# A gated scan and an RWKV-style feed-forward on 8 cores: the first sixteen work units reordered, their x and first weights loaded in f32

## The chip, the cores and the metric

The kernel runs on 8 cores of one Trainium2 chip. Each core computes one batch element of 4096 positions by 1024 channels, and the cores exchange nothing. The time is device microseconds of the slowest core. Before the change it is 733.23 us, the median of three runs (731.3, 733.23 and 734.04).

## The reference

```python
g = x @ Wg + bg ; v = x @ Wv + bv ; d = x @ Wd + bd          # x: [8, 4096, 1024], W: [1024, 1024]
a = 0.001 + 0.998 * sigmoid(d)
h[s] = a[s] * h[s-1] + sigmoid(g[s]) * tanh(v[s])             # linear scan over the 4096 positions
y1 = layernorm(x + h)                                         # over the 1024 channels
xr = mu_r*y1 + (1-mu_r)*y1[s-1] ; xk = mu_k*y1 + (1-mu_k)*y1[s-1]
out = layernorm(y1 + sigmoid(xr @ W_r) * (square(relu(xk @ W_k)) @ W_v))
```

## The kernel before, in words

Channels lie on the 128 partitions in 8 blocks (NB), positions on the free axis in 8 tiles (T) of 512 (N). The first part, up to about 373 us, works through 64 units (t, k), tile by tile, block by block (UNITS, L23). A unit is what `trio` (L731) issues on TensorE: three groups of 8 matmuls (weights g, v and d of output block k, over 8 input blocks) into three PSUM banks; two sets of three banks alternate. ScalarE empties them (`evac`: sigmoid, tanh, sigmoid; L396, L399, L402), VectorE multiplies (`product`, L545), GpSimd turns d into the decay (`affine`, L305), VectorE scans (`scan`, L557), and GpSimd keeps the last column as carry and adds the residual x (`z_add`, L312 and L319). Nothing plans at run time: every engine walks the same slots s = 0, 1, 2, ... in its own instruction order, and semaphores join them. An instruction that waits holds back all that stands behind it on its engine. Tables such as STAT_AT, SQ_AT and SUM_AT say in which slot a tile's statistics, squares and pair sums come. The second part, three products per tile in 64 more slots, isn't touched.

How the work starts: TensorE runs 36 matmuls on zeros (L728). SP loads tile 0 of x in f32, eight blocks of 256 KB (L221), and VectorE casts each to bf16 (L533). Unit 0 takes the input block as its outermost loop (L735), so it can begin with the first block; all other units take the group outermost. The weights of block k (three f32 pieces of 512 KB in memory) are cast by the DMA itself, issued by GpSimd (`load_wa`, L292): block 0 at once, blocks 1 to 3 after the fifth block of x has landed (L299), blocks 4 to 7 behind slots 0, 1, 3 and 4. The bf16 x of the later tiles comes the same way in two halves (`load_x`, L286), and the residual x of tiles 1 to 7 comes once more in f32 on SP's queue (`load_res`, L224). Tile 0's residual is its f32 x, which stays in y1a.

Buffers: z0 and z1 hold a tile's scan by turns until its normalized tile is stored. wrb, wkb and wob (second-part weights) are filled from slot 20 on (W_AT, L72).

Of the kernel before, what the change touches and what calls it, by code (L numbers as in the profile page):

```python
# [12 lines left out]
NB = 8  # L13
# [8 lines left out]

UNITS = [(t, k) for t in range(T) for k in range(NB)]  # L23
UIDX = {tk: u for u, tk in enumerate(UNITS)}
# [20 lines left out]
for t in range(T):  # L45
    at = STAT_AT[t]
    free = STAT_AT[t - 1] + 1 if t else 0
    squares = (at - 8, at - 6, at - 3, at - 3)
    for k in range(4):
        SUM_AT.setdefault(max(free, UIDX[(t, 4 + k)] + 1), []).append((t, k))  # L50
        SQ_AT.setdefault(squares[k], []).append((t, k))
        if t < LAST:
            SUM_AT.setdefault(NU + 8 * t + 8, []).append((T + t, k))
            SQ_AT.setdefault(NU + 8 * t + (7, 8, 9, 9)[k], []).append((T + t, k))
    ADD1_AT[at - 3] = t
    ADD2_AT[at - 2] = t
# [17 lines left out]

ZUSE = {t: (t % 2, t // 2 + 1) for t in range(T)}


def build_nc():
# [15 lines left out]
    with es:  # L94
# [43 lines left out]
        s_const, s_bpk = sem("const"), sem("bpk_in")  # L138
        s_wa = [[sem(f"w{g}{k}_in") for g in "gvd"] for k in range(NB)]
        s_xf = [sem(f"xf{k}_in") for k in range(NB)]  # L140
        s_xc = sem("x0_cast")
# [3 lines left out]
        s_st = [[sem(f"z{i}_out{h}") for h in range(2)] for i in range(2)]  # L145
        s_y1 = [sem(f"y1_{k}_in") for k in range(NB)]
# [17 lines left out]
        zqb = zq[:, :].bitcast(BF16)  # L164
        xf = y1a[:, 0:NB * N]
        y1buf = [y1a, z0]
        xk = [xra, xbf[1]]
# [9 lines left out]
        def zcols(q, lo, hi):  # L177
            if q >= T:
                return rb[(q - T) % 2][:, lo * N:hi * N]
            return (z0, z1)[ZUSE[q][0]][:, lo * N:hi * N]  # L180

# [37 lines left out]
        def _(sp):  # L219
            for k in range(NB):  # L220
                sp.dma_start(out=blk(xf, k), in_=xt[0, k // 4][:, (k % 4) * N:(k % 4 + 1) * N]).then_inc(s_xf[k], 16)  # L221
            sp.dma_start(out=bpk[:, :], in_=bpk_d).then_inc(s_bpk, 16)

            def load_res(u):  # L224
                t, k = UNITS[u]
                sp.wait_ge(s_z, u - 3 if u >= 12 else u - 7)
                sp.dma_start(out=ring(xres, u, 4), in_=xt[t, k // 4][:, (k % 4) * N:(k % 4 + 1) * N]).then_inc(s_xres[u % 4], 16)

            def load_y1(t, k):
                b, n = ZUSE[t]  # L230
                sp.wait_ge(s_st[b][k // 4], 16 * n)
                if t == 0:
                    sp.wait_ge(s_zero, 1)
                    sp.dma_start(out=y1now(0, k), in_=y1d3[:, k, 0:N]).then_inc(s_y1[k], 16)
                    return
                b, n = ZUSE[t - 1]
                sp.wait_ge(s_st[b][k // 4], 16 * n)
                if t == 1:
                    sp.wait_ge(s_st[0][0], 16 * ZUSE[6][1])
                    sp.wait_ge(s_st[0][1], 16 * ZUSE[6][1])  # L240
# [14 lines left out]
            for s in range(END):  # L255
                if 8 <= s + 3 < NU:
# [28 lines left out]
        def _(g):  # L285
# [22 lines left out]
            def z_add(u):  # L308
# [4 lines left out]
                g.wait_ge(s_car, u + 1)  # L313
                if t == 0:
                    residual = blk(xf, k)
                else:
                    g.wait_ge(s_xres[u % 4], 16 * (u // 4 - 1))
                    residual = ring(xres, u, 4)
# [17 lines left out]
            for s in range(END):  # L336
# [13 lines left out]
                if s in (2, 6, 9, 17, 25, 33, 41):  # L350
                    t = {2: 1, 6: 2, 9: 3, 17: 4, 25: 5, 33: 6, 41: 7}[s]
                    load_x(t, 0)
                    load_x(t, 1)
                if s == 12:
                    g.wait_ge(s_z, 8)
                    g.memset(bass.AP(y1a, 0, [[NB * (N + 1), 128], [N + 1, NB]]), 0.0).then_inc(s_zero, 1)
                if s in W_AT:
                    of, c = W_AT[s]
                    cols_c = slice(c * 2048, (c + 1) * 2048)
                    if of == 0:  # L360
                        g.dma_start(out=wrb[:, cols_c].rearrange("p (k n) -> p k n", k=2), in_=wr_d[2 * c:2 * c + 2].rearrange("k p n -> p k n")).then_inc(s_wr, 16)
# [164 lines left out]
        def _(v):  # L526
# [3 lines left out]
            v.memset(eps[:, :], EPS).then_inc(s_const, 1)  # L530
            for k in range(NB):
                v.wait_ge(s_xf[k], 16)
                v.tensor_copy(out=blk(xbf[0], k), in_=blk(xf, k)).then_inc(s_xc, 1)  # L533
            v.wait_ge(s_bpk, 16)
# [13 lines left out]
            def scan(u):  # L548
# [74 lines left out]

            for s in range(END):
                if s in ADD1_AT and s < NU + 8:
# [99 lines left out]
        def _(p):  # L725
            p.wait_ge(s_const, 4)

            for _ in range(36):  # L728
                p.matmul(out=psm[:, :], lhsT=ones[:, :], rhs=zs[:, 0:N], start=True, stop=True)

            def trio(u):  # L731
                t, k = UNITS[u]
                b = 3 * (u % 2)
                if u == 0:
                    for kc in range(NB):  # L735
                        p.wait_ge(s_xc, kc + 1)
                        for gi, w in enumerate((wgb, wvb, wdb)):
                            if kc == 0:
                                p.wait_ge(s_wa[0][gi], 16)
                            mm = p.matmul(out=bank[gi][:, :], lhsT=wt(w, 0, kc), rhs=blk(xin[0], kc),  # L740
                                          start=(kc == 0), stop=(kc == NB - 1))
# [3 lines left out]
                if t >= 1 and k == 0:  # L745
                    p.wait_ge(s_xbf[t % 3], 32 * (t // 3 + (t % 3 != 0)))
                for gi, (w, freed) in enumerate(((wgb, s_sg), (wvb, s_xs), (wdb, s_sd))):
                    if t == 0:
                        p.wait_ge(s_wa[k][gi], 16)
# [133 lines left out]
```

## Time and profile before

| | us |
|---|---|
| median of three runs | 733.23 |
| the profiled execution: time | 730.88 |
| its span on the slowest core, core 3 | 729.3 |
| its span on the fastest core, core 4 | 721.1 |
| TensorE busy in the span (3271 matmuls) | 699.4 |
| VectorE, ScalarE, GpSimd busy | 498.9, 440.4, 375.6 |

The profile shows one execution on its slowest core, in microseconds from the span's start; the time of the execution is a little longer than the span. A matmul's own row is longer than the distance to the next one, since matmuls are pipelined: what a group costs is the distance between the starts of two groups. A transfer's issue is shown on the engine that issues it; that it has landed shows only where somebody waited for it.

### The profile page before, as it was taken

What the parts mean: (1) busy time and instruction counts of PE and PEld (TensorE: products, weight loads), DVE (VectorE), ACT (ScalarE), POOL (GpSimd) and SP (SyncE); (2) the same over time, 40 slices, a digit from 0 to 9 for tenths busy, and PEclk for the clock granted to TensorE, in tenths of its full rate; (3) what the DMA queues carried; (4) which work ended last, traced back from release to release, by engine and by line L of the source; (5) the groups of instructions that cost most, each with busy time, mean ns of one, the idle gap of its engine ahead of it and who ended that gap; (6) DMA issues with size and microseconds to landing.
All of it is one profiled execution on the core that took longest, in us unless ns stands there. A gap on an engine that the chain in (4) does not pass through costs nothing.

```text
span 729.3 us, 11808 instructions; the slowest of 8 cores (721.1 to 729.3 us)
## 1 busy us (share of the span) xinstructions
PE 699.4 (96%) x3271; PEld 320.8 (44%) x3271; DVE 498.9 (68%) x493; ACT 440.4 (60%) x664; POOL 375.6 (51%) x380
## 2 busy tenths in 40 slices
PE   7976999999999999999999999999999999999993
PEld 2322444444444444444444444444444444444472
DVE  2222568677596867978986948587685848768467
ACT  0432464565646456585759597694859769485753
POOL 2553858677685877768680432516052251605232
PEclk9998999999999999999999999999999999999997
DMA  7996355547688688647223150604114060411123
GB/s 160 149 147 123 58 115 157 108 99 183 135 192 169 134 171 221 189 78 191 58 102 132 57 175 1 231 1 165 67 58 175 1 232 1 165 67 58 59 116 116
DMA packets 39951, 87.84 MB, mean 120 GB/s; under 512 B 3536, under 2 KB 5584, under 8 KB 38096
## 3 DMA queue, kind: packets, MB, share of 16 engines
q1 hardware_dynamic: 31152, 67.17, 30.0%
q0 software_dynamic: 8736, 19.93, 16.4%
q8 instruction: 28, 0.46, 0.2%
q14 instruction: 35, 0.29, 0.1%
HBM read 73.45 MB, written 33.55 MB: 147 GB/s over the span
## 4 chain that ended last, share of the span: by engine, by line
PE 89%; DMA 6%; DVE 1%; issue 1%; POOL 1%; ACT 1%; DVEq 0%; SPq 0%; ACTq 0%; POOLq 0%
PE b L777 43%; PE b L753 43%; DMA wgb<-wg 3%; DMA wvb<-wv 2%; DMA y1a<-xt 2%; PE psm L786 2%; PE b L811 1%; PE psq L788 0%; DVEq L94 0%; POOL z L319 0%; DVE r L678 0%; SPq L221 0%; ACT zq L414 0%; DVE r L668 0%; DVE acc L587 0%
## 5 line engine op out<-in xcount | busy, mean ns | idle before, releaser
L557 DVE TENSOR_TENSOR_SCAN z<-aa,carry,sg 128x512 f32<-128x512 f32 x64 | 89.3, 1395 | 60.2 <-POOL carry L312 40.7
L319 POOL TENSOR_TENSOR z<-z,xres 128x512 f32<-128x512 f32 x56 | 112.4, 2008 | 11.8 <-POOL carry L312 11.8
L753 PE MATMUL b<-xbf,wgb 128*128 128x512 bf16 x376 | 90.5, 384 | 10.2 <-DMA wgb<-wg 10.2
L777 PE MATMUL b<-kab,wob 128*128 128x512 bf16 x448 | 97.8, 379 | 0.0
L334 POOL TENSOR_TENSOR r<-r,y1a 128x512 f32<-128x512 f32 x32 | 37.1, 1182 | 110.9 <-DVE r L622 110.9
L753 PE MATMUL b<-xbf,wvb 128*128 128x512 bf16 x376 | 89.4, 381 | 2.8 <-DMA wvb<-wv 2.8
L753 PE MATMUL b<-xbf,wdb 128*128 128x512 bf16 x376 | 89.9, 382 | 0.2
L305 POOL TENSOR_SCALAR aa<-aa 128x512 f32<-128x512 f32 x64 | 44.3, 692 | 83.8 <-ACT aa L402 81.6
L435 ACT ACTIVATE rl<-b 128x512 f32<-128x512 f32 x64 | 37.9, 594 | 74.3 <-PE b L777 70.0
L402 ACT ACTIVATE aa<-b,bpk_s 128x512 f32<-128x512 f32 x64 | 44.0, 688 | 51.1 <-PE b L753 51.1
L545 DVE TENSOR_TENSOR sg<-sg,b 128x512 f32<-128x512 f32 x64 | 43.4, 678 | 41.4 <-ACT b L399 41.4
L334 POOL TENSOR_TENSOR r<-r,z 128x512 f32<-128x512 f32 x24 | 27.8, 1182 | 83.5 <-DVE r L622 83.5
L399 ACT ACTIVATE b<-b,bpk_s 128x512 f32<-128x512 f32 x64 | 42.3, 660 | 43.5 <-PE b L753 43.5
L777 PEld LDWEIGHTS b<-kab,wob 128*128 128x128 bf16 x448 | 43.8, 98 | 52.9
L396 ACT ACTIVATE sg<-b,bpk_s 128x512 f32<-128x512 f32 x64 | 44.0, 687 | 38.2 <-PE b L753 35.8
L753 PEld LDWEIGHTS b<-xbf,wgb 128*128 128x128 bf16 x376 | 36.9, 99 | 56.2 <-issue 13.2
L753 PEld LDWEIGHTS b<-xbf,wvb 128*128 128x128 bf16 x376 | 36.8, 98 | 48.1 <-issue 4.5
L753 PEld LDWEIGHTS b<-xbf,wdb 128*128 128x128 bf16 x376 | 36.8, 98 | 46.4 <-issue 3.7
L777 PE MATMUL b<-xbf,wrb 128*128 128x512 bf16 x256 | 56.6, 379 | 0.0
L777 PE MATMUL b<-xrb,wrb 128*128 128x512 bf16 x256 | 56.6, 379 | 0.0
L777 PE MATMUL b<-xra,wkb 128*128 128x512 bf16 x256 | 55.9, 379 | 0.0
L777 PE MATMUL b<-xbf,wkb 128*128 128x512 bf16 x256 | 55.9, 379 | 0.0
(105 smaller groups left out, 1169.5 us busy)
## 6 DMA issues: line engine op xcount, KB each, us to landing
y1d<-z SPq DMA_DIRECT2D x16, 1024.0 KB, 5.8
xres<-xt SPq DMA_DIRECT2D x56, 256.0 KB, 5.1
yt<-r SPq DMA_DIRECT2D x14, 1024.0 KB, 4.6
z<-y1d SPq DMA_DIRECT2D x32, 256.5 KB, 4.9
y1a<-y1d SPq DMA_DIRECT2D x24, 256.5 KB, 6.0
xbf<-xt POOLq DMA_DIRECT2D x10, 512.0 KB, 10.2
y1a<-xt SPq DMA_DIRECT2D x8, 256.0 KB, 10.8
wgb<-wg POOLq DMA_DIRECT2D x8, 256.0 KB, 13.6
```

Of the source, the lines that this page charges most:

```text
L305: g.tensor_scalar(out=ring(aa, u, 2), in0=ring(aa, u, 2), scalar1=0.998, scalar2=0.001, op0=ALU.mult, op1=ALU.add).then_inc(s_aff, 1)
L319: g.tensor_tensor(out=zb, in0=zb, in1=residual, op=ALU.add).then_inc(s_z, 1)
L334: g.tensor_tensor(out=zb, in0=zb, in1=y1now(t, k), op=ALU.add).then_inc(s_res, 1)
L396: a.activation(out=ring(sg, u, 2), in_=bank[b][:, :], func=AF.Sigmoid, bias=bpk[:, k:k + 1]).then_inc(s_sg, 1)
L399: a.activation(out=bank[b + 1][:, :], in_=bank[b + 1][:, :], func=AF.Tanh, bias=bpk[:, 8 + k:9 + k]).then_inc(s_tv, 1)
L402: a.activation(out=ring(aa, u, 2), in_=bank[b + 2][:, :], func=AF.Sigmoid, bias=bpk[:, 16 + k:17 + k]).then_inc(s_sd, 1)
L435: a.activation(out=ring(rl, n, 2), in_=bank[gidx % 6][:, :], func=AF.Relu).then_inc(s_rl, 1)
L545: v.tensor_tensor(out=ring(sg, u, 2), in0=ring(sg, u, 2), in1=bank[b + 1][:, :], op=ALU.mult).then_inc(s_xs, 1)
L557: v.tensor_tensor_scan(out=zcols(t, k, k + 1), data0=ring(aa, u, 2), data1=ring(sg, u, 2), initial=carry[:, k:k + 1], op0=ALU.mult, op1=AL ...
L753: mm = p.matmul(out=bank[b + gi][:, :], lhsT=wt(w, k, kc), rhs=blk(xin[t % 3], kc), start=(kc == 0), stop=(kc == NB - 1))
L777: mm = p.matmul(out=bank[gidx % 6][:, :], lhsT=wt(w, k, kc), rhs=blk(rhs, kc), start=(kc == 0), stop=(kc == NB - 1))
L786: p.matmul(out=psm[:, :], lhsT=ones[:, :], rhs=blk(zs, k), start=(k == 0), stop=(k == 3))
```

## The change

The units of tile 1 are placed between those of tile 0: (0,0), (0,1), (1,0), (1,1), (0,2), (1,2), (0,3) to (0,7), (1,3) to (1,7), then as before. Units (0,0) and (1,0) both take the input block outermost. Both tiles' x is loaded by SP in f32 and cast by VectorE, and serves as residual too (`load_x(1)` and tile 1's `load_res` are gone). Weight blocks 0 (in six halves) and 1 (in three pieces) are loaded in f32 by ScalarE's queue and cast by VectorE. SP's second x waits for the v piece of block 1, ScalarE's block 1 for the sixth x block, GpSimd's blocks 2 and 3 for the fifth x block of tile 1. The f32 pieces lie in wrb, wob and wkb, tile 2's scan in y1a. The matmuls on zeros are 16 ahead and two behind each of the first six input blocks of unit 0.

```diff
-UNITS = [(t, k) for t in range(T) for k in range(NB)]
+UNITS = [(0, 0), (0, 1), (1, 0), (1, 1), (0, 2), (1, 2), (0, 3), (0, 4), (0, 5), (0, 6), (0, 7),
+         (1, 3), (1, 4), (1, 5), (1, 6), (1, 7)]
+UNITS += [(t, k) for t in range(2, T) for k in range(NB)]
-STAT_AT = {t: 8 * t + 11 for t in range(T)}
+STAT_AT = {0: 14, 1: 20}
+STAT_AT.update({t: 8 * t + 11 for t in range(2, T)})
...
 # SP
+            load_first(0)                      # eight DMAs of 256 KB, xt[t] to xf[t]
+            sp.wait_ge(s_wf1[1], 16)
+            load_first(1)
...
 # GpSimd
-            load_wa(0)
-            g.wait_ge(s_xf[4], 16)
-            for k in range(1, 4):
-                load_wa(k)
+            g.wait_ge(s_xf[1][4], 16)
+            load_wa(2)
+            load_wa(3)
...
-                if s in (0, 1, 3, 4):
-                    load_wa({0: 4, 1: 5, 3: 6, 4: 7}[s])
+                if s < 4:
+                    load_wa(4 + s)
...
 # ScalarE
+            a.dma_start(out=bpk[:, :], in_=bpk_d).then_inc(s_bpk, 16)
+            for h in range(2):
+                for gi, w in enumerate((wg_d, wv_d, wd_d)):
+                    a.dma_start(out=blk(wf, 3 * h + gi), in_=w[0][:, h * N:(h + 1) * N]).then_inc(s_wf[h][gi], 16)
+            a.wait_ge(s_xf[0][5], 16)
+            for gi, w in enumerate((wg_d, wv_d, wd_d)):
+                a.dma_start(out=wf1[:, gi * 1024:(gi + 1) * 1024], in_=w[1]).then_inc(s_wf1[gi], 16)
...
 # VectorE, in place of the loop's slots 0 and 1
+            cast_x(0, 0)
+            for gi in range(3): cast_w(gi, 0)
+            for k in range(1, 4): cast_x(0, k)
+            for gi in range(3): cast_w(gi, 1)
+            for k in range(4, NB): cast_x(0, k)
...
+            cast_w1(0)
+            product(0)
+            cast_w1(1)
+            cast_w1(2)
+            scan(0)
+            cast_x(1, 0)
+            cast_x(1, 1)
+            product(1)
+            cast_x(1, 2)
+            cast_x(1, 3)
+            scan(1)
+            for k in range(4, NB):
+                cast_x(1, k)
...
 # TensorE
-            for _ in range(36):
+            for _ in range(16):
...
-                if u == 0:
+                if k == 0 and t < 2:           # input block outermost; t == 0 waits for s_wc too
...
+                        if t == 0 and kc < 6:
+                            for _ in range(2):
+                                p.matmul(out=psm[:, :], lhsT=ones[:, :], rhs=zs[:, 0:N], start=True, stop=True)
```

## Rows read from the trace of the kernel before

**Rows 1.** Spans and granted TensorE clock of the slowest and the fastest core
```profile
core 3: 729.3 us, clock 0.983
...
core 4: 721.1 us, clock 0.990
```

**Rows 2.** Chain of waits on core 3: start us, us, what
```profile
2.91 12.10 DMA y1a<-xt
...
17.85 12.39 DMA wvb<-wv
...
43.30 19.68 DMA wgb<-wg
...
63.22 33.03 PE b L753 x144
...
97.33 41.44 PE b L753 x192
```

**Rows 3.** Stretches of core 3: engines' busy us (instructions), clock, DMA share, GB/s
```profile
0.00:5.00 5.00, 2.95 (x8) 1.03 (x9) 0.68 (x4) 0.00 (x0) 2.03 (x7) 1.00 0.32 31
5.00:10.00 5.00, 5.00 (x24) 2.25 (x23) 0.85 (x2) 0.00 (x0) 0.00 (x0) 1.00 1.00 185
10.00:15.00 5.00, 2.27 (x11) 0.81 (x9) 0.85 (x2) 0.00 (x0) 0.00 (x0) 1.00 1.08 272
...
60.00:65.00 5.00, 1.78 (x5) 0.70 (x6) 0.00 (x0) 0.00 (x0) 1.30 (x2) 0.50 1.07 204
```

**Rows 4.** TensorE in order of time, core 3: start, us, line, what, [idle before]
```profile
21.39 1.89 PE L753 MATMUL b<-xbf,wgb 128*128 128x512 bf16 x8
...
63.22 3.57 PE L753 MATMUL b<-xbf,wgb 128*128 128x512 bf16 x8 [7.25 <-DMA wgb<-wg]
66.58 2.04 PE L753 MATMUL b<-xbf,wvb 128*128 128x512 bf16 x8
68.46 1.89 PE L753 MATMUL b<-xbf,wdb 128*128 128x512 bf16 x8
70.18 1.89 PE L753 MATMUL b<-xbf,wgb 128*128 128x512 bf16 x8
```

**Rows 5.** DMA rate in 40 slices of 10 to 20 us, core 3
```profile
GB/s 270 270 279 262 262 262 279 254 262 270 262 262 270 262 262 254 287 246 295 377 377 418 410 343 206 86 5 0 0 0 0 0 41 25 172 172 131 131 172 188
```

**Rows 6.** SP, VectorE, ScalarE and GpSimd in order of time, core 3
```profile
1.06 5.47 SPq L221 DMA_DIRECT2D y1a<-xt  x8
...
15.55 0.60 POOL L294 DMA_DIRECT2D wgb<-wg  x1 [12.18 <-DMA y1a<-xt]
...
16.14 0.68 POOL L295 DMA_DIRECT2D wvb<-wv  x1
16.27 0.43 DVE L533 CAST xbf<-y1a 128x512 bf16<-128x512 f32 x1 [0.24 <-DMA y1a<-xt]
...
17.08 0.52 DVE L533 CAST xbf<-y1a 128x512 bf16<-128x512 f32 x1 [0.38 <-DMA y1a<-xt]
...
17.85 0.56 POOL L295 DMA_DIRECT2D wvb<-wv  x1
...
21.20 1.28 ACT L396 ACT_TABLE_LOAD   x1 [21.20 <-PE b L740]
...
23.84 0.69 DVE L545 TENSOR_TENSOR sg<-sg,b 128x512 f32<-128x512 f32 x1 [6.17 <-ACT b L399]
...
24.53 0.61 POOL L305 TENSOR_SCALAR aa<-aa 128x512 f32<-128x512 f32 x1 [4.01 <-ACT aa L402]
...
25.31 1.28 DVE L557 TENSOR_TENSOR_SCAN z<-aa,carry,sg 128x512 f32<-128x512 f32 x1 [0.78 <-POOL aa L305]
```

**Rows 7.** DMA issues by line: KB each, median us to landing, whole span
```profile
y1a<-xt SPq DMA_DIRECT2D x8, 256.0 KB, 10.8
wgb<-wg POOLq DMA_DIRECT2D x8, 256.0 KB, 13.6
wvb<-wv POOLq DMA_DIRECT2D x8, 256.0 KB, 14.4
```

**Rows 8.** The tile xres: time from issue to landing over its 56 transfers
```profile
DMA to landing us min/median/max: 3.0/5.1/11.2
```

**Rows 9.** GpSimd pair sums between 80 and 90 us, core 3
```profile
80.27 2.08 POOL L328 TENSOR_TENSOR zs<-z 128x512 bf16<-128x512 f32 x1
...
85.78 1.27 POOL L328 TENSOR_TENSOR zs<-z 128x512 bf16<-128x512 f32 x1
```

More of the change, by code:

```diff
@@ L72 @@
 W_AT = {20 + 3 * i: (i // 4, i % 4) for i in range(12)}
-ZUSE = {t: (t % 2, t // 2 + 1) for t in range(T)}
+ZUSE = {0: (0, 1), 1: (1, 1), 2: (2, 1), 3: (0, 2), 4: (1, 2), 5: (0, 3), 6: (1, 3), 7: (0, 4)}
 def build_nc():
@@ L138, in build_nc @@
         s_const, s_bpk = sem("const"), sem("bpk_in")
-        s_wa = [[sem(f"w{g}{k}_in") for g in "gvd"] for k in range(NB)]
-        s_xf = [sem(f"xf{k}_in") for k in range(NB)]
-        s_xc = sem("x0_cast")
+        s_wa = {k: [sem(f"w{g}{k}_in") for g in "gvd"] for k in range(2, NB)}
+        s_xf = [[sem(f"xf{t}_{k}_in") for k in range(NB)] for t in range(2)]
+        s_wf = [[sem(f"wf{h}_{g}_in") for g in "gvd"] for h in range(2)]
+        s_wf1 = [sem(f"wone_{g}_in") for g in "gvd"]
+        s_xc, s_wc = [sem("x0_cast"), sem("x1_cast")], sem("w_cast")
         s_wr, s_wk, s_wo = sem("wr_in"), sem("wk_in"), sem("wo_in")
@@ L144, in build_nc @@
         s_xres = [sem(f"xres{i}_in") for i in range(4)]
-        s_st = [[sem(f"z{i}_out{h}") for h in range(2)] for i in range(2)]
+        s_st = [[sem(f"z{i}_out{h}") for h in range(2)] for i in range(3)]
         s_y1 = [sem(f"y1_{k}_in") for k in range(NB)]
@@ L164, in build_nc @@
         zqb = zq[:, :].bitcast(BF16)
-        xf = y1a[:, 0:NB * N]
-        y1buf = [y1a, z0]
+        xf = [y1a[:, 0:NB * N], wrb[:, :].bitcast(F32)]
+        wf = wob[:, :].bitcast(F32)
+        wf1 = wkb[:, :].bitcast(F32)
+        y1buf = [y1a, z1]
         xk = [xra, xbf[1]]
@@ L179, in zcols @@
                 return rb[(q - T) % 2][:, lo * N:hi * N]
-            return (z0, z1)[ZUSE[q][0]][:, lo * N:hi * N]
+            return (z0, z1, y1a)[ZUSE[q][0]][:, lo * N:hi * N]
         def z3(q, h):
@@ L219, in _, with load_first @@
         def _(sp):
-            for k in range(NB):
-                sp.dma_start(out=blk(xf, k), in_=xt[0, k // 4][:, (k % 4) * N:(k % 4 + 1) * N]).then_inc(s_xf[k], 16)
-            sp.dma_start(out=bpk[:, :], in_=bpk_d).then_inc(s_bpk, 16)
+            def load_first(t):
+                for k in range(NB):
+                    sp.dma_start(out=blk(xf[t], k),
+                                 in_=xt[t, k // 4][:, (k % 4) * N:(k % 4 + 1) * N]).then_inc(s_xf[t][k], 16)
+            load_first(0)
+            sp.wait_ge(s_wf1[1], 16)
+            load_first(1)
             def load_res(u):
                 t, k = UNITS[u]
-                sp.wait_ge(s_z, u - 3 if u >= 12 else u - 7)
+                sp.wait_ge(s_z, u - 3 if u >= 20 else u - 7)
                 sp.dma_start(out=ring(xres, u, 4), in_=xt[t, k // 4][:, (k % 4) * N:(k % 4 + 1) * N]).then_inc(s_xres[u % 4], 16)
@@ L238, in load_y1 @@
                 if t == 1:
-                    sp.wait_ge(s_st[0][0], 16 * ZUSE[6][1])
-                    sp.wait_ge(s_st[0][1], 16 * ZUSE[6][1])
+                    sp.wait_ge(s_st[1][0], 16 * ZUSE[6][1])
+                    sp.wait_ge(s_st[1][1], 16 * ZUSE[6][1])
                 else:
@@ L313, in z_add @@
                 g.wait_ge(s_car, u + 1)
-                if t == 0:
-                    residual = blk(xf, k)
+                if t < 2:
+                    residual = blk(xf[t], k)
                 else:
-                    g.wait_ge(s_xres[u % 4], 16 * (u // 4 - 1))
+                    g.wait_ge(s_xres[u % 4], 16 * (u // 4 - 3))
                     residual = ring(xres, u, 4)
@@ L347, in _ @@
                     pair_sum(q, k)
-                if s in (0, 1, 3, 4):
-                    load_wa({0: 4, 1: 5, 3: 6, 4: 7}[s])
-                if s in (2, 6, 9, 17, 25, 33, 41):
-                    t = {2: 1, 6: 2, 9: 3, 17: 4, 25: 5, 33: 6, 41: 7}[s]
+                if s < 4:
+                    load_wa(4 + s)
+                if s in (5, 12, 17, 25, 33, 41):
+                    t = {5: 2, 12: 3, 17: 4, 25: 5, 33: 6, 41: 7}[s]
                     load_x(t, 0)
                     load_x(t, 1)
-                if s == 12:
-                    g.wait_ge(s_z, 8)
+                if s == 40:
+                    g.wait_ge(s_st[2][0], 16)
+                    g.wait_ge(s_st[2][1], 16)
                     g.memset(bass.AP(y1a, 0, [[NB * (N + 1), 128], [N + 1, NB]]), 0.0).then_inc(s_zero, 1)
@@ L360, in _ @@
                     if of == 0:
+                        if c == 0:
+                            g.wait_ge(s_z, UIDX[(1, NB - 1)] + 1)
                         g.dma_start(out=wrb[:, cols_c].rearrange("p (k n) -> p k n", k=2), in_=wr_d[2 * c:2 * c + 2].rearrange("k p n -> p k n")).then_inc(s_wr, 16)
                     elif of == 1:
+                        if c == 0:
+                            g.wait_ge(s_wc, 6)
                         g.dma_start(out=wob[:, cols_c].rearrange("p (k n) -> p k n", k=2), in_=wo_d[2 * c:2 * c + 2].rearrange("k p n -> p k n")).then_inc(s_wo, 16)
                     else:
+                        if c == 0:
+                            g.wait_ge(s_wc, 9)
                         g.dma_start(out=wkb[:, cols_c].rearrange("p (k n) -> p k n", k=2), in_=wk_d[2 * c:2 * c + 2].rearrange("k p n -> p k n")).then_inc(s_wk, 16)
@@ L530, in _, with cast_x, cast_w, cast_w1 @@
             v.memset(eps[:, :], EPS).then_inc(s_const, 1)
-            for k in range(NB):
-                v.wait_ge(s_xf[k], 16)
-                v.tensor_copy(out=blk(xbf[0], k), in_=blk(xf, k)).then_inc(s_xc, 1)
+            def cast_x(t, k):
+                v.wait_ge(s_xf[t][k], 16)
+                v.tensor_copy(out=blk(xbf[t], k), in_=blk(xf[t], k)).then_inc(s_xc[t], 1)
+            def cast_w(gi, h):
+                w = (wgb, wvb, wdb)[gi]
+                v.wait_ge(s_wf[h][gi], 16)
+                v.tensor_copy(out=w[:, h * N:(h + 1) * N], in_=blk(wf, 3 * h + gi)).then_inc(s_wc, 1)
+            def cast_w1(gi):
+                w = (wgb, wvb, wdb)[gi]
+                v.wait_ge(s_wf1[gi], 16)
+                v.tensor_copy(out=w[:, 1024:2048], in_=wf1[:, gi * 1024:(gi + 1) * 1024]).then_inc(s_wc, 1)
+            cast_x(0, 0)
+            for gi in range(3):
+                cast_w(gi, 0)
+            for k in range(1, 4):
+                cast_x(0, k)
+            for gi in range(3):
+                cast_w(gi, 1)
+            for k in range(4, NB):
+                cast_x(0, k)
             v.wait_ge(s_bpk, 16)
@@ L556, in scan @@
                     v.wait_ge(s_st[b][k // 4], 16 * (n - 1))
+                if t == 2 and k == 0:
+                    v.wait_ge(s_z, UIDX[(0, NB - 1)] + 1)
                 v.tensor_tensor_scan(out=zcols(t, k, k + 1), data0=ring(aa, u, 2), data1=ring(sg, u, 2),
@@ L622, in gated @@
                 v.tensor_tensor(out=zb, in0=zb, in1=bank[gidx % 6][:, :], op=ALU.mult).then_inc(s_om, 1)
-            for s in range(END):
+            cast_w1(0)
[9 more added lines that the diff above has]
+            scan(1)
+            for k in range(4, NB):
+                cast_x(1, k)
+            for s in range(2, END):
                 if s in ADD1_AT and s < NU + 8:
@@ L733, in trio @@
                 b = 3 * (u % 2)
-                if u == 0:
+                if k == 0 and t < 2:
                     for kc in range(NB):
[L736 to L740, printed above, removed]
+                        p.wait_ge(s_xc[t], kc + 1)
+                        for gi, (w, freed) in enumerate(((wgb, s_sg), (wvb, s_xs), (wdb, s_sd))):
+                            if t == 0 and kc % 4 == 0:
+                                p.wait_ge(s_wc, 3 * (kc // 4) + gi + 1)
+                            if t == 1 and kc == 0:
+                                p.wait_ge(freed, u - 1)
+                            mm = p.matmul(out=bank[b + gi][:, :], lhsT=wt(w, 0, kc), rhs=blk(xin[t], kc),
                                           start=(kc == 0), stop=(kc == NB - 1))
@@ L743, in trio @@
                                 mm.then_inc(s_trio, 1)
+                        if t == 0 and kc < 6:
+                            for _ in range(2):
+                                p.matmul(out=psm[:, :], lhsT=ones[:, :], rhs=zs[:, 0:N], start=True, stop=True)
                     return
-                if t >= 1 and k == 0:
-                    p.wait_ge(s_xbf[t % 3], 32 * (t // 3 + (t % 3 != 0)))
+                if t >= 2 and k == 0:
+                    p.wait_ge(s_xbf[t % 3], 32 * (t // 3 + (t % 3 == 2)))
                 for gi, (w, freed) in enumerate(((wgb, s_sg), (wvb, s_xs), (wdb, s_sd))):
-                    if t == 0:
+                    if t == 0 and k == 1:
+                        p.wait_ge(s_wc, 6 + gi + 1)
+                    elif t == 0:
                         p.wait_ge(s_wa[k][gi], 16)
```

4 lines of the change are left out of this document (2 added, 2 removed).

## The prediction

> **What bounds the kernel now.** I read the cores first: the slowest has 729.3 us, the fastest 721.1, at clocks of 0.983 and 0.990 [rows 1]. Something differs between cores by 8 us that is not the steady work. Next the chain of waits [rows 2]: from 63.22 us on it is matmul upon matmul, 41.44 us for 192, that is 0.216 us each and 5.18 us for a unit of 24; TensorE alone sets the pace there. Before that the chain is made of transfers: x for 12.10 us, then weights for 12.39 and 19.68. So only the first 63 us can be won, and the reader should see there that at 63.22 just six units are done (144 matmuls, 31.1 us of work at that pace). The stretches say why [rows 3]: from 5 us on the DMA engines are full (share 1.00, 1.08, 1.07 at 60 to 65). Each unit of tile 0 wants a fresh 1.57 MB of f32 weights and gives only 5.18 us of work for it. The TensorE rows [rows 4] give the reference point: unit 6 starts at 63.22 after 7.25 us without work, its first eight matmuls take 3.36 us to the next group's start, later eight 1.72; unit 7 starts at 70.18. What follows unit 7's start takes 729.3 - 70.18 = 659.1 us. I count everything to that point.
>
> **The change, part by part.** It makes each early weight block serve two units, so after the first four units the weights have twice the time; and it removes 2.1 MB of residual loads and 2.1 MB of cast loads of tile 1 for 2.1 MB in f32. From unit 3 on I find nothing that TensorE waits for (below). The question is when unit 2, (1,0), the first of tile 1, ends; call it E. Then come units 3 to 6, 4 x 5.18 = 20.7 us, and the 659.1: span = E + 679.8.
>
> E follows from a chain of transfers that wait for each other, with one order of instructions in it that costs a stall:
>
> 1. Sixth block of x, tile 0. Before, x and weight block 0 (2.10 + 1.57 = 3.67 MB of f32) were all in when the last cast could start at 17.08 [rows 6], with full DMA engines from 5 us on. The same bytes now come by SP and ScalarE. If both queues share, the sixth x block is in with ScalarE's sixth piece, two blocks (0.52 MB) before the end. The best rate is read where only the f32 queue was left: 377 to 418 GB/s [rows 5], I use 390; 0.52 MB is 1.3 us, so 15.7 us if the total stays, 13.0 if it all ran at 390 from 5 us. I take 15.0.
> 2. Weight block 1. ScalarE issues its three pieces, about 0.5 us each (SP's eight took 5.47, 0.68 each, with a full queue) [rows 6]. What a transfer costs beside its bytes: the quickest 256 KB landed in 3.0 us [rows 8], 0.7 of it bytes at 390, so 2.3 fixed (from the median 5.1 it would be 4.4). The v piece is in at 15.0 + 0.5 + 2.3 + 1.05 MB/390 (2.7) = 20.5.
> 3. x of tile 1. SP wakes and issues; the fifth block lands at 20.5 + 0.2 + 2.3 + 1.31 MB/390 (3.4, as much as five issues at 0.68) = 26.4. Bounds of this time L: 22.4 (13.0, fixed cost 1.3) to 31.4 (15.7, fixed cost 4.4).
> 4. GpSimd. This is the stall. It waits for that fifth block before its first load, and `affine(0)` stands behind six loads. Its wait ended at about 15.05 and the first issue began at 15.55, loads take 0.53 to 0.68, say 0.56, affine 0.61 [rows 6]: 0.5 + 6 x 0.56 + 0.2 + 0.61 = 4.7. VectorE has `scan(0)` ahead of `cast_x(1, 0)`, and scan(0) waits for affine(0). So scan(0) can't start before S = L + 4.7 = 31.1, though x of tile 1 is landing from 23 on and unit 1 is done by about 27.
> 5. Unit 1 is not the limit: unit 0 ends near 19 to 21 (21.39 before), its sigmoid and tanh with the table load end 2.6 later, product(0) and two casts of 128x1024 (twice a 0.43) follow, 24.4; groups v and d of unit 1 then take 3.5: about 27 to 28, before 31.1.
> 6. Unit 2. scan 1.28 and a cast 0.43 [rows 6] bring the first block at S + 1.85. VectorE's order is then cast 1, product(1), casts 2 and 3, scan(1), casts 4 to 7: the fifth block is ready at S + 5.6, the last at S + 7. TensorE has stood some 4 us, and after such a pause the granted clock was 0.50 [rows 3], 1.2 GHz, with 0.42 us a matmul until 3.36 us were worked [rows 4]. Three input blocks at that price (3.8) and five at 0.65: E = S + 8.9 = 40.0; with the full clock throughout, S + 7.6.
>
> Sum: span 40.0 + 679.8 = 719.8; the execution was 1.58 longer than its span, so 721.4, against its own 730.88: 9.5 us faster. The median of the runs shown is 2.35 above that execution, and the cores differ by 8 us in just the stretch that changes, so I add next to nothing for it: **721.5 us**. With L's bounds (and the full clock at the low end) the same working gives 716 to 726.5.
>
> Edits that I cost at nothing. The nine weight casts and eight x casts on VectorE (0.43 per 512 columns) lie where it waits for transfers anyway; where they don't, they are in steps 5 and 6. The twelve matmuls on zeros in unit 0 (0.22 to 0.43 each) lie between arriving blocks; uncovered they cost up to 2.6 us in unit 0, and that is hidden by the gap before unit 2. Weight blocks 2 and 3 are issued from 26.9 on; before, block 1's first piece was issued at 15.55 and used at 21.39 [rows 4, 6], at most 5.8 us later. Block 2 is wanted at E + 5.2 = 45.2, block 3 at 55.5; even with the 14.4 of the median [rows 7] block 2 comes at 42 to 44. Block 7, behind slot 3 (about 51), is wanted at 81. The statistics of tile 1 put three pair sums into GpSimd's slot 15 where one stood per slot: 1.27 to 2.08 each [rows 9], up to 4.2 more in that slot, which delays affine(16) and scan(16). The sigmoid that waits for scan(16) is unit 18's, ten us later than unit 16's, so it is covered; if not, it costs up to 4 us once. Tile 2's scan in y1a waits for z_add of (0,7), five units before it; its store is out long before slot 40.
>
> **Two rules weighed.** The second queue for the same transfers: rows 3 show the 16 DMA engines full at 185 and 272 GB/s while both an f32 and a casting queue fed them. The Trainium skill, "DMA: Bandwidth & Descriptors", section "Issuing engines are not separate DMA queues", says that transfers started by several engines share the same 16 DMA engines, so that a second queue saves only issue time. By that rule step 1 stays at its 15.7 and the time would be 722.2; by the f32-only rate of rows 5 with an earlier end it is the 721.5 or less.
>
> GpSimd's loads beside VectorE's casts: a load took 0.68 with a cast beside it and 0.56 without [rows 6]. The Trainium skill, "SBUF — State Buffer", section "SBUF: two separate sides", says that an f32 copy on VectorE can lock GpSimd out while it writes descriptors, so that such a load waits. In step 4 VectorE is itself waiting, so by the rule the six loads go at 0.56 as well; only block 4's three loads stand beside casts, by rule or row 0.4 us in all, ahead of affine(1) and scan(1), which the fifth cast then waits for.
>
> **The rivals.** *A, the transfers are quicker and the stall closes.* If x's sixth block is in at 11 and the fixed cost is 1.3, L is 19.2 and scan(0) waits for VectorE's own casts (24.4) instead; E is about 33, the time 714.5. For it: pure f32 traffic reached 418 [rows 5]. Against: before 5 us the engines moved only 31 GB/s [rows 3].
>
> *B, three transfers in series eat the gain (slower).* Before, loads waited for nothing but bytes; now block 1 waits for x, x of tile 1 for block 1, and GpSimd for x of tile 1. If each landing takes what it took under load (x 12.1 in the chain, weights 14.4, then 12.1 [rows 2, 7]) the times are 15.7, 30.6, 45; S is 49.5, E 58.4, the time 739.8. It decides from L = 35.9 on, where E is 49.5 and nothing is won. Against: those landings came with two dozen transfers queued ahead, here at most five.
>
> *C, a later unit waits.* Block 2 late by 2 us, or the pair sums of slot 15 uncovered by 4: 723.5 to 728. For it: transfers took up to 19.68 [rows 2] with several blocks in the queue. Against: the covers above.
>
> *D, the order alone gains nothing*, since the ramp is bound by all bytes, not by their order: then unit 7 would still start near 70 and the time be 731. Against: fewer bytes are needed by unit 6 (blocks 0 to 3, both x: 10.5 MB of source instead of blocks 0 to 6 and x, 13.1).
>
> **Chances.** Forecast (716 to 726.5) 0.66, A 0.13, B 0.04, C 0.12, D 0.05. What can be told from no change is 0.5%, 3.7 us: faster means below 729.6. Forecast, A and most of C are faster: 0.90; D, a part of C and a B that is only half as bad make no change: 0.07; slower 0.03. Range for 8 in 10: 714.5 to 727.5.
>
> **What would show it.** In the new trace: the chain before the steady stretch goes through x of tile 1, GpSimd's loads, affine(0), scan(0) and casts; TensorE is idle from about 27 to 33 with GpSimd's affine as what VectorE waited for; unit 7, (0,4), starts near 60.7 instead of 70.18, and no gap follows. Wrong, if unit 2 follows unit 1 without a gap (A), if the x of tile 1 lands after 33 (B), or if gaps stand between units 4 and 20 (C).

## The result: 0.3% faster where 1.6% was forecast

Over 13 runs of each the changed kernel takes 730.4 us and the kernel before 732.62; the ratio is 0.9971, 95% interval 0.996 to 0.9981. That is a small gain, within the 0.5% that I called no change, and 2.9 us above the top of my range. Two of the changed kernel's 13 runs took 804.66 and 820.23 us, with four cores at a lower granted clock, and the ratio leaves such runs of either kernel out. The profiled execution's slowest core is now core 2. The cores (us, mean granted clock; [rows 1] before):

```profile
core 0: 723.3 us, clock 0.988
core 1: 726.0 us, clock 0.984
core 2: 728.8 us, clock 0.979
core 3: 724.9 us, clock 0.981
core 4: 727.4 us, clock 0.983
core 5: 723.8 us, clock 0.984
core 6: 723.7 us, clock 0.981
core 7: 725.9 us, clock 0.985
```

These lines show something that I had not looked at. Of the cores 0 and 1, 2 and 3, 4 and 5, 6 and 7 one is ahead and one behind: in the 11 runs that the ratio counts, 42 of the 44 pairs have one core above the median of the eight and one below it. In the profiled execution of the kernel before, the cores ahead took 721.1 to 723.4 us and those behind 727.1 to 729.3; here they take 723.3 to 724.9 and 725.9 to 728.8. So in these two executions the gain is on the cores behind, which set the time, and there is none on the others.

The chain of waits of core 2 (start us, us, what; [rows 2] before):

```profile
6.59 11.94 DMA y1a<-xt
...
18.97 5.97 DMA wkb<-wv
...
26.95 6.94 DMA wrb<-xt
...
38.02 0.62 POOL aa L317
...
40.66 8.20 PE b L805 x24
48.86 62.16 PE b L823 x288
```

This is the chain that I had drawn, link by link: x of tile 0, the v piece of weight block 1, x of tile 1, GpSimd's affine, casts, unit (1,0), and from there matmul upon matmul. Only the times at its links are later. GpSimd's loads of blocks 2 and 3 stand in it between x of tile 1 and affine. The same place in order of time, core 2 (start, us, engine, line, what, [idle before, released by]):

```profile
34.52 0.75 POOL L307 DMA_DIRECT2D wgb<-wg  x1 [33.81 <-DMA wrb<-xt]
...
38.02 0.61 POOL L317 TENSOR_SCALAR aa<-aa 128x512 f32<-128x512 f32 x1
...
38.80 1.28 DVE L606 TENSOR_TENSOR_SCAN z<-aa,carry,sg 128x512 f32<-128x512 f32 x1 [9.77 <-POOL aa L317]
...
40.66 0.58 PE L805 MATMUL b<-xbf,wgb 128*128 128x512 bf16 x1 [6.78 <-DVE xbf L560]
...
48.70 1.89 PE L823 MATMUL b<-xbf,wgb 128*128 128x512 bf16 x8
```

The predicted stall is there: TensorE idle for 6.78 us, VectorE for 9.77 behind affine(0), and affine(0) behind six loads that wait for x. E, where unit (1,1) starts, is 48.70 where I had 40.0, and unit 7 starts at 69.42 where I had 60.7. Behind E 728.8 - 48.70 = 680.1 us follow; I had 679.8. Over the eight cores of this execution the rest is 679.7 to 680.1, so the whole error lies ahead of E, and rival C, a later unit that waits, falls.

The stretches of core 2 (engines' busy us with counts, clock, DMA share, GB/s; [rows 3] before) show at what rate the transfers went:

```profile
5.00:10.00 5.00, 2.36 (x10) 0.88 (x8) 0.43 (x1) 0.00 (x0) 0.00 (x0) 1.00 0.81 165
10.00:15.00 5.00, 0.96 (x2) 0.20 (x2) 0.85 (x2) 0.00 (x0) 0.00 (x0) 0.73 0.94 313
15.00:20.00 5.00, 4.37 (x13) 1.70 (x14) 2.29 (x6) 0.00 (x0) 0.00 (x0) 0.58 0.66 230
20.00:25.00 5.00, 5.00 (x25) 2.29 (x24) 2.54 (x7) 0.49 (x1) 0.00 (x0) 1.00 0.82 267
25.00:30.00 5.00, 3.00 (x14) 1.18 (x13) 1.89 (x3) 3.21 (x5) 0.00 (x0) 0.94 0.77 183
30.00:35.00 5.00, 3.88 (x12) 1.24 (x10) 0.00 (x0) 1.35 (x2) 0.48 (x1) 0.72 0.91 282
```

I had reckoned with 390 GB/s. No stretch reaches it: they move 165 to 313, with the DMA engines busy for 0.66 to 0.94 of the time and almost nothing but f32 loads under way. The rate inside 25 to 35 us, in 40 slices, core 2 ([rows 5] before, for 10 to 20 us):

```profile
GB/s 377 442 131 0 0 49 139 229 139 107 74 106 98 156 115 246 287 262 336 360 369 393 369 385 401 328 164 74 98 139 262 385 385 352 360 336 336 320 131 49
```

Two slices at the end of block 1's load show the rate that I used, 377 and 442; the third has 131. Then nothing for half a microsecond, then some 2.5 us at 49 to 229 GB/s, though the x loads had been issued from 25.01 on, and only then 246 to 401.

### The profile page after: what moved, and what is told of

It reads as the page before. It is cut to its first block, busy times and chain, and to the rows that moved or that the text cites. A ratio compares the mean times of both kernels' runs of the same rounds, so it can differ in the third digit from the quotient of the medians.

```text
span 728.8 us, 11820 instructions; the slowest of 8 cores (723.3 to 728.8 us)
## 1 busy us (share of the span) xinstructions
PE 698.5 (96%) x3263; PEld 320.9 (44%) x3263; DVE 503.7 (69%) x510; ACT 439.9 (60%) x664; POOL 373.4 (51%) x372
## 4 chain that ended last, share of the span: by engine, by line
PE 90%; DMA 3%; DVE 2%; issue 2%; SPq 1%; ACT 1%; POOL 1%; DVEq 0%; ACTq 0%; POOLq 0%
PE b L847 43%; PE b L823 42%; DMA y1a<-xt 2%; PE psm L856 2%; PE b L881 1%; PE b L805 1%; SPq L230 1%; DMA wrb<-xt 1%; DMA wkb<-wv 1%; PE psq L858 0%; ACT zq L440 0%; DVE acc L636 0%; DVE r L741 0%; DVE z L622 0%; DVEq L98 0%
## 5 line engine op out<-in xcount | busy, mean ns | idle before, releaser
L606 DVE TENSOR_TENSOR_SCAN z<-aa,carry,sg 128x512 f32<-128x512 f32 x56 | 78.0, 1392 | 64.2 <-POOL carry L324 36.4
L823 PE MATMUL b<-xbf,wvb 128*128 128x512 bf16 x368 | 87.8, 382 | 2.0 <-DVE wvb L570 2.0
L823 PE MATMUL b<-xbf,wdb 128*128 128x512 bf16 x368 | 87.8, 382 | 0.0
L823 PE MATMUL b<-xbf,wgb 128*128 128x512 bf16 x368 | 86.9, 379 | 0.0
L331 POOL TENSOR_TENSOR z<-z,xres 128x512 f32<-128x512 f32 x40 | 80.6, 2016 | 8.4 <-POOL carry L324 8.4
L317 POOL TENSOR_SCALAR aa<-aa 128x512 f32<-128x512 f32 x64 | 47.0, 735 | 67.2 <-ACT aa L428 64.5
```

What stands on the lines that cost most here:

```text
L317: g.tensor_scalar(out=ring(aa, u, 2), in0=ring(aa, u, 2), scalar1=0.998, scalar2=0.001, op0=ALU.mult, op1=ALU.add).then_inc(s_aff, 1)
L331: g.tensor_tensor(out=zb, in0=zb, in1=residual, op=ALU.add).then_inc(s_z, 1)
L823: mm = p.matmul(out=bank[b + gi][:, :], lhsT=wt(w, k, kc), rhs=blk(xin[t % 3], kc), start=(kc == 0), stop=(kc == NB - 1))
```

## The experiments

The time of each is the median of its runs, the ratio is to the kernel before, run on the same chip beside it. E is read on the slowest core of the profiled execution.

**1. affine(0) ahead of the wait, scan(1) behind the casts.**

```diff
 # GpSimd
+            affine(0)
             g.wait_ge(s_xf[1][4], 16)
             load_wa(2)
 ...
-                if s < NU:
+                if 0 < s < NU:
                     affine(s)
 # VectorE
-            scan(1)
             for k in range(4, NB):
                 cast_x(1, k)
+            scan(1)
```

> Theory (order on GpSimd): the first sixteen units run without a gap once unit (1,0) has ended, so time = E + 681.5, with E its end on the slowest core (48.7 in the changed kernel). With affine(0) ahead of the wait for x of tile 1, and scan(1) behind the last cast, unit (1,0) follows the landing of its x: last block at about 36, E = 37.5 to 38.5, time 719 to 720, some 10.5 us below the changed kernel. Rival (transfers): weight block 2, still issued only at 34.5, then comes too late for unit (0,2) at 43 and takes back half of it or more: 723 to 727, with a wait for wgb before the fifth unit.

723.49 us, ratio 0.9896 (0.988 to 0.9911): by the ratios 5.5 us below the changed kernel. Core 6, the slowest (three more lines of it stand at the end of the next section):

```profile
27.32 1.09 POOL L313 TENSOR_SCALAR aa<-aa 128x512 f32<-128x512 f32 x1 [26.62 <-ACT aa L429]
...
28.09 2.29 PE L824 MATMUL b<-xbf,wvb 128*128 128x512 bf16 x8 [2.00 <-DVE wvb L571]
...
28.89 1.26 DVE L607 TENSOR_TENSOR_SCAN z<-aa,carry,sg 128x512 f32<-128x512 f32 x1
...
38.40 1.89 PE L824 MATMUL b<-xbf,wgb 128*128 128x512 bf16 x8
```

E is 38.40, inside the 37.5 to 38.5 forecast, and the 6.78 us of idle TensorE are gone: from 28.09 on it has none before E. The time misses the forecast by 3.5 us because this core loses that much later: 721.7 - 38.40 = 683.3, with waits for the statistics (zqs, 2.5 us) and for a product (1.6 us) behind E. The time lies in the rival's range, but what the rival says doesn't happen: weight block 2 held up nothing.

**2. The loads don't wait for each other.**

```diff
 # SP
-            sp.wait_ge(s_wf1[1], 16)
 # ScalarE
-            a.wait_ge(s_xf[0][5], 16)
```

> SP's loads of tile 1 no longer wait for weight block 1, nor ScalarE's weight block 1 for x of tile 0; GpSimd's order is that of the changed kernel. Theory (waits in series cost empty DMA time): the DMA engines stay full, the fifth block of tile 1 lands at 27 to 28 instead of 33.9, E falls by 6 to 42 to 43, time 724 to 725. Rival (bytes and slow starts, not the waits): the same bytes share the engines, x of tile 0 and block 0 come later by what tile 1 and block 1 come earlier, the fifth block of tile 1 lands above 32 and the time stays within 2 us of the changed kernel.

728.78 us, ratio 0.9966 (0.9953 to 0.9979): not told apart from the changed kernel. Core 2, the slowest:

```profile
8.23 8.76 SPq L230 DMA_DIRECT2D wrb<-xt  x8
...
32.67 0.75 POOL L306 DMA_DIRECT2D wgb<-wg  x1 [31.97 <-DMA wrb<-xt]
```

Two stretches of core 6, whose E is the last of the eight (the columns are those of [rows 3]):

```profile
15.00:20.00 5.00, 4.97 (x18) 2.00 (x18) 1.31 (x4) 0.00 (x0) 0.00 (x0) 0.74 0.96 284
20.00:25.00 5.00, 1.94 (x9) 0.81 (x8) 1.86 (x5) 0.00 (x0) 0.00 (x0) 0.95 0.98 233
```

The loads of tile 1 are issued 17 us sooner (8.23 instead of 25.01) and its fifth block lands at 32.0 instead of 33.8. Unit (0,0) pays: it ends at 23.7 to 28.6 over the cores where it had ended at 23.2 to 25.4. The theory had one thing right: the DMA engines are now full (0.96 and 0.98 where core 2 of the changed kernel had 0.66 and 0.82). But full engines move 284 and 233 GB/s here, so on the slow cores the fifth block comes as late as the rival said. E does fall, to 45.49 on core 2 and to 47.11 at most, and the time doesn't follow it all the way, since core 2 loses 3 us behind E (728.5 - 45.49 = 683.0). On cores 0 and 4 GpSimd did start its loads at 27.3 and 28.0, but those cores don't set the time.

**3. Both edits together.**

> Both edits. Theory: the gains add up to what TensorE can use: unit (1,0) ends at 33 to 35, time 715 to 717. Rival (transfers): unit (0,0) and (0,1) come later since four loads share the engines from the start, and weight block 2 is wanted sooner than it lands; no better than the affine edit alone, 719 or more.

724.63 us, ratio 0.9906 (0.9887 to 0.9925), the same as the first edit alone. The rival holds: taking the waits away gains nothing beside the first edit.

**4. The bias load behind weight block 0.**

```diff
-            a.dma_start(out=bpk[:, :], in_=bpk_d).then_inc(s_bpk, 16)
             for h in range(2):
                 ...
+            a.dma_start(out=bpk[:, :], in_=bpk_d).then_inc(s_bpk, 16)
```

> Only the place of the small bias load differs: behind the six halves of weight block 0 on ScalarE's queue instead of ahead of them. Theory A (its 128 short rows at the queue's head hold up the first loads, which moved 1.0 MB in the first 10 us): the sixth x block lands 2 to 3 us earlier than 18.5 and the time falls by 2 to 3 us. Theory B (the slow start is that of two hardware queues or of cold memory, not of this load): no change within 1 us.

730.2 us, ratio 0.9989 (0.9979 to 1.0). No gain. ScalarE goes on behind the sixth x block at 16.3 to 19.1 us over the cores, where it went on at 16.1 to 19.0 in the changed kernel; theory A falls.

**5. On the first: block 1's casts ahead of product(0).**

```diff
             cast_w1(0)
-            product(0)
             cast_w1(1)
             cast_w1(2)
+            product(0)
```

> On the kernel with affine(0) ahead: the casts of the v and d pieces of weight block 1 stand ahead of product(0) on VectorE. There TensorE stood only once after unit (0,0), 2.0 us for the cast of the v piece, and then worked at the low clock for a while. Theory (TensorE's own chain now sets E): the gap closes, E falls by 2 to 3.5 us to about 35.5 on the slowest core, time 720.5 to 721.5. Rival (x of tile 1 sets E): its last cast starts at 33.8 to 36, unit (1,0) can't end more than 1 us earlier, time within 1 us of 723.5.

721.03 us, ratio 0.985 (0.9833 to 0.9867), in the theory's range. Core 2, the slowest:

```profile
24.89 1.89 PE L824 MATMUL b<-xbf,wgb 128*128 128x512 bf16 x8
26.61 1.89 PE L824 MATMUL b<-xbf,wvb 128*128 128x512 bf16 x8
28.34 1.89 PE L824 MATMUL b<-xbf,wdb 128*128 128x512 bf16 x8
30.66 0.38 PE L806 MATMUL b<-xbf,wgb 128*128 128x512 bf16 x1 [0.43 <-DVE xbf L561]
...
35.62 0.38 PE L806 MATMUL b<-xbf,wgb 128*128 128x512 bf16 x1 [2.08 <-DVE xbf L561]
```

Unit (0,1) runs without the 2.00 us gap and at the full clock (a group every 1.72 us). But E is not the 35.5 of the theory on this core: x of tile 1 now holds TensorE there (2.08), and E is 39.49. Over the eight cores E is 34.6 to 39.5, on average 1.3 us below experiment 1. So both theories have their part.

**6. On the fifth: no matmuls on zeros inside unit (0,0).**

```diff
-                        if t == 0 and kc < 6:
-                            for _ in range(2):
-                                p.matmul(out=psm[:, :], lhsT=ones[:, :], rhs=zs[:, 0:N], start=True, stop=True)
```

> On the kernel before this one: the twelve matmuls on zeros inside unit (0,0) are left out. Theory: they lie on TensorE's own chain from 15.6 on (0.43 each, up to 3.4 us), so unit (0,0) ends 2 to 3.5 us earlier and E goes with it as far as x of tile 1 lets it, time 718.5 to 720.5. Rival (they pay for themselves by the clock): without them TensorE stays at 1.2 GHz longer, unit (0,0) ends no earlier and the time is the same or worse.

719.14 us, ratio 0.9823 (0.9805 to 0.9841). Core 2, the slowest:

```profile
21.42 0.38 PE L806 MATMUL b<-xbf,wgb 128*128 128x512 bf16 x1 [2.09 <-DVE xbf L561]
25.69 1.89 PE L821 MATMUL b<-xbf,wgb 128*128 128x512 bf16 x8
...
31.64 0.38 PE L806 MATMUL b<-xbf,wgb 128*128 128x512 bf16 x1 [0.61 <-DVE xbf L561]
...
37.37 1.89 PE L821 MATMUL b<-xbf,wgb 128*128 128x512 bf16 x8
```

A further gain by the medians (1.9 us), but the intervals overlap, so it isn't clear of the noise. On this core unit (0,0) ends no sooner (25.69 against 24.89), as it waits for x of tile 0; on average over the cores it ends 1.0 us and E comes 0.7 us sooner. What TensorE waits for now is x of either tile. There is no sign that the zeros paid for themselves.

**7. On the changed kernel: weight block 0 by GpSimd's casting loads, as before.** ScalarE's six halves and VectorE's six casts are gone, `load_wa(0)` stands first on GpSimd.

> On the changed kernel: weight block 0 alone goes back to casting loads from GpSimd, as in the kernel before; ScalarE's queue then carries the biases and block 1. Theory (the first loads are slower on two hardware queues than on one beside GpSimd's): the sixth x block lands at 14.6 to 16 as before instead of 16 to 18.5, all the chain behind it moves by 2 us, E about 46.5, time 728 to 728.8. Rival (it is the bytes): the sixth block lands within 0.7 us of the changed kernel's and so does the time.

727.97 us, ratio 0.9946 (0.993 to 0.9961), just below the forecast; the interval just meets that of the changed kernel. Core 2, the slowest:

```profile
16.97 0.46 ACTq L408 DMA_DIRECT2D wkb<-wv  x1
...
32.71 0.53 POOL L307 DMA_DIRECT2D wgb<-wg  x1 [29.31 <-DMA wrb<-xt]
```

The sixth x block lets ScalarE go on at 16.6 on this core where it was 18.6 (on average over the cores 16.4 and 17.7), and GpSimd starts its loads 1.8 us sooner. So block 0 in f32 made x of tile 0 later by one to two microseconds, not sooner. The edit changes two things at once, though: the queue, and what is written. A casting load reads f32 and writes bf16, half the bytes, and the profile counts what is written; an f32 load writes all. In the kernel before, core 3, up to 17.1 us:

```profile
DMA packets 1728, 2.90 MB, mean 170 GB/s; under 512 B 320, under 2 KB 320, under 8 KB 1728
...
q0 software_dynamic: 432, 0.79, 24.9%
```

In the changed kernel, core 2, up to 18.6 us:

```profile
DMA packets 2099, 3.59 MB, mean 193 GB/s; under 512 B 356, under 2 KB 356, under 8 KB 2099
...
q10 hardware_dynamic: 994, 1.57, 29.6%
```

The queue of block 0 moves 1.57 MB instead of 0.79, and the mean rate of all queues is higher, not lower. Whether the second hardware queue or the 0.79 MB more makes x late was not separated.

**8. The new order of units alone**, with the kernel before's way of loading: blocks 0 and 1 and the bf16 x of tile 1 cast by GpSimd's loads, nothing cast on VectorE but x of tile 0, the f32 x of tile 1 behind it on SP as residual.

```diff
 # GpSimd
             load_wa(0)
             g.wait_ge(s_xf[0][4], 16)
             load_wa(1)
             load_x(1, 0)
             load_x(1, 1)
             load_wa(2)
             load_wa(3)
 # SP
             load_first(0)
             sp.dma_start(out=bpk[:, :], in_=bpk_d).then_inc(s_bpk, 16)
             sp.wait_ge(s_xbf[1], 32)
             load_first(1)
```

> The new order of units and statistics alone: weights and bf16 x of tile 1 by GpSimd's casting loads as in the kernel before (block 0; after the fifth x block, block 1, x of tile 1, blocks 2 and 3), no weight casts on VectorE, 36 matmuls on zeros ahead and none inside; tile 1's f32 x comes behind its bf16 x on SP's queue, as residual. Theory (the order is what wins, the f32 loads by a chain of waits what loses): block 1 lands by 25 as before, x of tile 1 by 31 to 32, E about 37, time 718 to 720. Rival (D of the prediction, bytes set the ramp whatever the order): E stays above 45 or weight blocks 2 to 4 come late, time 727 or more.

723.18 us, ratio 0.9877 (0.9858 to 0.9896): 9 us faster than the kernel before and 6.9 faster than the changed kernel, by the ratios. Core 1, the slowest:

```profile
32.02 3.57 PE L792 MATMUL b<-xbf,wgb 128*128 128x512 bf16 x8 [4.44 <-DMA xbf<-xt]
35.38 2.90 PE L792 MATMUL b<-xbf,wvb 128*128 128x512 bf16 x8
...
39.84 1.89 PE L792 MATMUL b<-xbf,wgb 128*128 128x512 bf16 x8
```

x of tile 1 lands at 32.0, at the forecast; E is 39.84, three microseconds late, since TensorE starts at the low clock (the first eight matmuls last 3.36 us to the next group, as in [rows 4], and the next eight 2.74, where a group at the full clock takes 1.72). No gap from weight blocks follows; behind E this core waits 2.1 us for the statistics (zqs) and 1.4 for a product. The order wins, and rival D falls.

**9. affine(0) moved, scan(1) left where it was.**

> Only affine(0) is moved ahead of GpSimd's wait; scan(1) stays ahead of VectorE's last four casts of tile 1. Theory: the same wait comes back one step later, since scan(1) waits for affine(1), which still stands behind nine loads that begin when the fifth block has landed (about 34 + 0.6 + 5.1 + 0.6 = 40 on the slowest core); the last four casts then end at 43, E is 44 to 45, time 725 to 726.5: less than half way to the 723.5 of both edits is not reached, 4 to 5 us below the changed kernel. Rival (only the first block's start counts): as good as both edits, 723 to 724.

729.54 us, ratio 0.998 (0.997 to 0.999): nothing gained over the changed kernel. My theory had the mechanism and a size too small by 3 us. Core 5, whose E is the last of the eight:

```profile
40.24 1.28 DVE L607 TENSOR_TENSOR_SCAN z<-aa,carry,sg 128x512 f32<-128x512 f32 x1 [6.40 <-POOL aa L313]
41.44 2.43 DVE L561 CAST xbf<-wrb 128x512 bf16<-128x512 f32 x4
...
43.01 0.59 PE L806 MATMUL b<-xbf,wgb 128*128 128x512 bf16 x1 [6.55 <-DVE xbf L561]
...
47.16 1.89 PE L824 MATMUL b<-xbf,wgb 128*128 128x512 bf16 x8
```

The same wait comes back one step on: 6.55 us idle in the middle of unit (1,0) instead of 6.78 ahead of it. I had left out the low clock behind it: the last twelve matmuls take 4.15 us. The other half of experiment 1, scan(1) moved alone, was not run.

**10 to 12. Two more edits on the best version, alone and together:** block 0 by GpSimd's casting loads (10), SP's loads of tile 1 behind the g piece of block 1 (11), both (12).

> On the best version so far (affine first, block 1's casts first, no zeros inside unit (0,0); 719.1): weight block 0 by GpSimd's casting loads again. Theory: SP's loads of tile 1 start some 1.3 us earlier as they did on the changed kernel (20.3 to 23.7 instead of 21.7 to 25.0) and x of tile 1 is what TensorE waits for on the slow cores, so E falls by about 1 us: 717.5 to 718.5. Rival: the d piece of block 0 comes later by that path (16 to 16.8 instead of 15.6), unit (0,0) with it, and the time stays at 719 or rises.

> On the best version so far: SP's loads of tile 1 wait for the g piece of block 1 instead of the v piece. Theory (waits in series): they start 1.3 us earlier, E falls by about 1 us, 718 to 718.5. Rival (bytes): the v and d pieces of block 1 come later by as much, unit (0,1) with them, time 719 or more, as when all waits were dropped.

> Both of these edits on the best version. Theory: they add up, 716.5 to 718. Rival: with the same bytes on the same engines nothing is left to win by order, 718.5 to 720.

718.62 (0.9834, 0.9818 to 0.985), 718.68 (0.983, 0.9813 to 0.9848) and 719.07 (0.9834, 0.9816 to 0.9851). None is told apart from version 6 (0.9823). That agrees with the last rival: these two moves win nothing more. So version 6 and these three are the fastest here, 12 to 13 us (1.7%) below the kernel before.

## Why the prediction was wrong, step by step

| time on the slowest core, us | predicted | core 2 of the changed kernel | own error |
|---|---|---|---|
| 1: sixth block of x in | 15.0 | 18.5 | +3.5 |
| 2: from there to block 1's v piece | 5.5 | 6.4 | +0.9 |
| 3: from there to the fifth block of tile 1 (L) | 5.9 | 8.9 | +3.0 |
| 4: from there to scan(0) (S) | 4.7 | 4.9 | +0.2 |
| 6: from there to E | 8.9 | 9.9 | +1.0 |
| E to the end of the span | 679.8 | 680.1 | +0.3 |
| span | 719.8 | 728.8 | +9.0 |

**The mechanism was right, the size of steps 1 and 3 was not.** The stall on GpSimd was foretold, priced within 0.2 us, and experiment 1 shows it by taking it away together with its successor on VectorE; experiment 9 shows that the successor, step 6's scan(1), holds as firmly by itself. What failed is that L, 33.8 to 33.9, lies above even my upper bound of 31.4. Over the eight cores L is 29.2 to 30.5 on the one core of each pair and 32.0 to 33.8 on the other, so the bound fails just on the cores that set the time. The 1.3 us of fixed cost in my lower bound stands in no row; here the eight loads of tile 1 on core 2 took 4.5 us at the least, bytes included.

*Step 1.* I let the kernel before's 17.08 shrink, with 15.7 as its upper bound, because a second hardware queue "shares". It grew to 18.5. Two premises were wrong. The bytes are the same only in memory: 0.79 MB more are written. And the sixth x block did not come two blocks ahead of the end: when it was in, 3.59 of the 3.69 MB had been moved. The rule that I had weighed and priced at 0.7 us was on the right side: the Trainium skill, "DMA: Bandwidth & Descriptors", section "Issuing engines are not separate DMA queues", says that more issuing engines only save issue time. Here even that was not saved: SP's eight issues took 5.7 to 7.9 us over the cores, where they took 5.1 to 5.5 before and 5.1 to 6.2 in experiment 7. Experiment 4 excludes the bias load as the cause; between the second hardware queue and the bytes experiment 7 doesn't decide.

*Step 3.* A rate read where one queue ran out its tail (390) is not the rate of this burst: it took 8.9 us from the v piece's landing for five blocks of 256 KB, with some 2.5 us of slow start in it. By my own sign (x of tile 1 after 33) this is rival B, three transfers in series eating the gain, but with an L of 33.8 and not 45. And the series is not the main reason: without the waits (experiment 2) the block lands just 1.8 us sooner on that core, though the engines are full. Why full engines move only 233 to 284 GB/s there stays open. Two sums of the rivals don't come out: by its own landings B's L is 42.9 and its time 737.9, and A's L is 20.4, not 19.2; neither changes a reading.

*Step 5* held in that unit 1 is not the limit, though unit 1 ended near 33.9 where I had 27 to 28. It was beside the point only as long as step 4 stood. Once the stall is gone, TensorE's own chain through units (0,0) and (0,1) takes over, and the edits that I had costed at nothing cost something: product(0) ahead of the casts of block 1 (2.0 us idle and the low clock after it, experiment 5), and perhaps the zeros (1.9 us by the medians, not clear of the noise, experiment 6). In the prediction both were hidden by the gap before unit 2, and that was right for the kernel as it is.

*A* falls, since unit 2 didn't follow unit 1 without a gap. *D*, the rival that bytes alone set the ramp, falls with experiment 8. The gain of the reordering is about 9 us, by chance the gain that I forecast for the whole change; its own way of loading gives 7 back, and 5.5 of them return when the one wait is taken away in both its places (experiment 1).

*The second rule that I weighed* is now seen with its price: in experiment 1 GpSimd's loads do stand beside VectorE's casts of tile 1 (core 6):

```profile
31.42 0.55 POOL L308 DMA_DIRECT2D wvb<-wv  x1
...
31.95 0.77 POOL L309 DMA_DIRECT2D wdb<-wd  x1
32.71 0.68 POOL L307 DMA_DIRECT2D wgb<-wg  x1
```

0.68 to 0.77 instead of 0.55. That agrees with the Trainium skill, "SBUF — State Buffer", section "SBUF: two separate sides", in direction. The length of a load alone doesn't tell, though: the first load behind the wait took 0.75 in the changed kernel (at 34.52) with VectorE idle. It cost no time here, since weight block 2 was not yet wanted.

## What to carry to other kernels

When a load is given a wait, read everything that stands behind that wait on its engine: here an elementwise instruction of 0.6 us behind six loads stopped two other engines for 7 to 10 us, and moving it together with its successor was worth more than twice what the whole change had brought. When such a wait is taken away, look for the next instruction of the same kind before trusting the gain; half of the repair won nothing. Take the rate of a transfer from a stretch like the one that the new kernel will have, price every chain link by an issue-to-landing time of such a stretch, not by bytes over the best rate, and remember that an f32 load in place of a casting load writes twice the bytes. Read such times on more than one core: here neighbouring cores differed by 2 to 4 us in the landing that mattered.

## What the runs showed that I had not expected

Two f32 queues brought the first 3.7 MB later than one f32 and one casting queue did (the sixth x block lets ScalarE issue at 18.6 against 16.6 on core 2), though the DMA engines were said to be busy 81 to 94% of 5 to 15 us. And on core 2 the burst of x starts slowly, near 100 GB/s for some 2.5 us, while the 1.57 MB of block 1, asked for after a like pause, rose to 426 GB/s within 1.3 us (21.5 to 22.75 us). Whether that is the rows of 2 KB against 4 KB, the memory that x lies in, or the other cores' traffic was not tried. The trace speaks for the last: from 25 to 30 us the cores 0 and 1 move 286 and 166 GB/s, 3 and 2 274 and 183, 5 and 4 293 and 164, 6 and 7 310 and 132 (each core's times count from its own start). The sum is 442 to 457 in all four pairs, and what one core has more the other has less. No run shows how a core does without its neighbour. What causes the loss of 1.5 to 3.5 us behind E on a few cores, near the two tiles' statistics, that experiments 1, 2, 8 and 9 show, stays open too.
